# A pre-norm transformer block: a new order of projections between attention tiles, and the first feed-forward chunk directly behind the last attention values

## The diff under test

Five things change. The list `FILL` is reordered, so that broadcasts stand between other pieces, and the layer-norm steps are hung on other pieces; the pieces are dealt so that after a one-tick piece a pair of tiles gets no further one in the longer chunks. On TensorE, two tiles' values come ahead of the pieces. The transposes of feed-forward chunk 0 (from `z2` in memory) are done as pieces of the last attention chunk. The first feed-forward chunk starts right behind the last values, and the last chunk's broadcasts, output projections and layer norms are placed behind its hidden blocks (`TAIL`, `TAIL_DVE`, `TAIL_ACT`). For that the buffers of the feed-forward part lie elsewhere, and its weights are loaded in other portions.

```diff
-FILL = [... """q4 q5 q6 q7 k4 nq1 b0 b1 k5 b2 b3 k6 b4 b5 k7 b6 b7 v4 nk1 w0 w1
-v5 v6 s1 v7 t0 t1 t2 t3 w2 w3 q0 q1 q2 q3 w4 w5 k0 nq0 k1 k2 k3 w6 w7 v0 nk0 v1 v2 s0 v3""".split()]
+FILL = [... """q4 q5 q6 q7 b0 k4 nq1 k5 b1 k6 b2 k7 b3 v4 nk1 v5 s1 v6 b4 v7 b5
+t0 b6 t1 b7 t2 t3 w0 w1 q0 q1 w2 w3 q2 q3 k0 w4 w5 nq0 k1 k2 k3 w6 w7 v0 nk0 v1 v2 s0 v3""".split()]
...
+TAIL = {0: "b0 b1", 1: "b2 b3 b4", 2: "b5 b6 b7", 3: "w0 w1", 6: "w2 w3", 9: "w4 w5", 12: "w6 w7"}
+TAIL_DVE = {0: "b0 b1", 1: "b2 b3 b4", 2: "b5 b6 b7", 3: "w0 w1", 4: "a0", 6: "x0 w2 w3", 7: "s0 a1",
+            9: "z0 x1 w4 w5", 10: "s1 a2", 12: "z1 x2 w6 w7", 13: "s2 a3", 15: "z2 x3", 16: "s3", 18: "z3"}
+TAIL_ACT = {5: "f0", 8: "g0 f1", 11: "g1 f2", 14: "g2 f3", 17: "g3"}
...
+def order(g):
+    if g != NCH - 1:
+        return FILL
+    rest = [x for x in FILL if x[0] != "t"]
+    at = {j: [("t", i)] for i, j in enumerate((("b", 5), ("w", 0), ("w", 2), ("w", 4)))}
+    return [y for x in rest for y in [x] + at.get(x, [])]
...
+                at, pos = at + 1, 0
+                if n == 1 and every > 0 and ntiles(g) > 4:
+                    break
...
                     scores(step)
                     scores(step + 1)
-                    for kind, i, lo, hi in portion:
-                        fill(g, kind, i, lo, hi)
                     if step >= 2:
                         values(step - 2)
                         values(step - 1)
+                    for kind, i, lo, hi in portion:
+                        fill(g, kind, i, lo, hi)
             for t in range(NSTEP - 2, NSTEP):
                 values(t)
-            for kind, i, lo, hi in PORTIONS[NCH][0]:
-                fill(NCH, kind, i, lo, hi)
...
-            for i in range(4):
-                turn(0, i)
             for c in range(NCH):
-                pe.wait_ge(S.tev, 4 * (c + 1))
+                if c == 0:
+                    all_emptied(GROUP_NO[NCH - 1, "t", 3])
+                else:
+                    pe.wait_ge(S.tev, 4 * c)
...
                     last.then_inc(S.umm, 1)
+                    if c == 0:
+                        for kind, i in named(TAIL.get(hc, "")):
+                            fill(NCH, kind, i, 0, TICKS[kind])
...
-                    elif hc == 0:
-                        v.wait_ge(S.z2d, 4 * NCH)
-                    v.tensor_tensor(hb[:, hc, :], sg[hc % 2][:], ubank[hc % 2],
+                    v.tensor_tensor(hb[hc][:], sg[hc % 2][:], ubank[hc % 2],
                                     ALU.mult).then_inc(S.hm, 1)
+                    if c == 0:
+                        for kind, i in named(TAIL_DVE.get(hc, "")):
+                            tail(kind, i)
```

More of the change, by code:

```diff
@@ L26 @@
 NPB = 4
-FILL = [(x[:-1], int(x[-1])) for x in """q4 q5 q6 q7 k4 nq1 b0 b1 k5 b2 b3 k6 b4 b5 k7 b6 b7 v4 nk1 w0 w1
-v5 v6 s1 v7 t0 t1 t2 t3 w2 w3 q0 q1 q2 q3 w4 w5 k0 nq0 k1 k2 k3 w6 w7 v0 nk0 v1 v2 s0 v3""".split()]
+FILL = [(x[:-1], int(x[-1])) for x in """q4 q5 q6 q7 b0 k4 nq1 k5 b1 k6 b2 k7 b3 v4 nk1 v5 s1 v6 b4 v7 b5
+t0 b6 t1 b7 t2 t3 w0 w1 q0 q1 w2 w3 q2 q3 k0 w4 w5 nq0 k1 k2 k3 w6 w7 v0 nk0 v1 v2 s0 v3""".split()]
 TICKS = {"q": 8, "k": 8, "v": 8, "w": 8, "b": 1, "nq": 1, "nk": 1, "t": 4, "s": 1}
[L36 to L45, removed]
+LN1_STAT = {("q", 3): (2, 0), ("k", 3): (2, 1), ("q", 5): (1, 2), ("k", 6): (1, 3)}
+LN1_R = {("k", 0): (2, 0), ("w", 6): (2, 1), ("q", 6): (1, 2), ("k", 7): (1, 3)}
+LN1_Z = {("w", 4): (2, 0), ("w", 7): (2, 1), ("q", 7): (1, 2), ("v", 4): (1, 3)}
+LN3_A = {("q", 0): 0, ("q", 2): 1, ("nq", 0): 2, ("v", 0): 3}
+LN3_R = {("q", 0): 0, ("q", 2): 1, ("nq", 0): 2, ("v", 0): 3}
+LN3_X = {("q", 1): 0, ("q", 3): 1, ("k", 1): 2, ("v", 1): 3}
+LN2_S0 = {("w", 2): 0, ("k", 0): 1, ("k", 2): 2, ("v", 2): 3}
+LN2_S1 = {("w", 3): 0, ("w", 4): 1, ("k", 3): 2, ("s", 0): 3}
+LN2_R = {("w", 3): 0, ("w", 4): 1, ("k", 3): 2, ("s", 0): 3}
+LN2_Z = {("q", 2): 0, ("w", 5): 1, ("w", 6): 2, ("v", 3): 3}
+TAIL = {0: "b0 b1", 1: "b2 b3 b4", 2: "b5 b6 b7", 3: "w0 w1", 6: "w2 w3", 9: "w4 w5", 12: "w6 w7"}
+TAIL_DVE = {0: "b0 b1", 1: "b2 b3 b4", 2: "b5 b6 b7", 3: "w0 w1", 4: "a0", 6: "x0 w2 w3", 7: "s0 a1",
+            9: "z0 x1 w4 w5", 10: "s1 a2", 12: "z1 x2 w6 w7", 13: "s2 a3", 15: "z2 x3", 16: "s3", 18: "z3"}
+TAIL_ACT = {5: "f0", 8: "g0 f1", 11: "g1 f2", 14: "g2 f3", 17: "g3"}
 SEMS = """d_cf d_gb d_cb d_ce d_xin d_xr0 d_xr1 d_xr2 d_x1s0 d_x1s1 d_x1s2 d_z2s d_wo d_zi0 d_zi1
@@ L94, in here @@
 def here(g, kind, i):
+    if kind == "t" and g == NCH - 1:
+        return True
     return 0 <= chunk_of(g, kind, i) < NCH
@@ L101, in normed, with named, ticks @@
     return 1 <= g <= NCH
+def named(text):
+    return [(x[0], int(x[1:])) for x in text.split()]
+def order(g):
[4 more added lines that the diff above has]
+    return [y for x in rest for y in [x] + at.get(x, [])]
+def ticks(g, kind, i):
+    return TICKS[kind] if here(g, kind, i) else min(2, TICKS[kind])
 def portions(g):
-    items = [(k, i, TICKS[k]) for k, i in FILL]
+    items = [(k, i, ticks(g, k, i)) for k, i in order(g)]
     if g < 0 or g >= NCH:
@@ L109, in portions @@
     steps = [width(g, tau)[0] + 100 for _ in range(8) for tau in range(ntiles(g))]
-    total, every = sum(n for _, _, n in items), sum(steps)
-    out, done, at, pos, before = [], 0, 0, 0, 0
+    left, every = sum(n for _, _, n in items), sum(steps)
+    out, at, pos = [], 0, 0
     for m in range(0, len(steps), 2):
-        done += steps[m] + steps[m + 1]
-        goal = -(-total * done // every)
+        room = -(-left * (steps[m] + steps[m + 1]) // every)
+        every -= steps[m] + steps[m + 1]
         duo = []
-        while at < len(items) and goal > before + pos:
+        while at < len(items) and room > 0:
             k, i, n = items[at]
-            take = min(n - pos, goal - before - pos)
+            take = min(n - pos, room)
             duo.append((k, i, pos, pos + take))
-            pos += take
+            pos, room, left = pos + take, room - take, left - take
             if pos == n:
-                at, pos, before = at + 1, 0, before + n
+                at, pos = at + 1, 0
+                if n == 1 and every > 0 and ntiles(g) > 4:
+                    break
         out.append(duo)
@@ L130, in ended @@
 def ended(g, m):
-    return [(kind, i) for kind, i, lo, hi in PORTIONS[g][m] if hi == TICKS[kind]]
+    return [(kind, i) for kind, i, lo, hi in PORTIONS[g][m] if hi == ticks(g, kind, i)]
 def on_act(g, kind):
     return kind in ("q", "k", "v") and (g < 0 or g % 4 < 2 or (g % 4 == 2 and kind == "v"))
-GROUPS = [(g, k, i) for g in range(-1, NCH + 1) for k, i in FILL if here(g, k, i)]
+GROUPS = [(g, k, i) for g in range(-1, NCH + 1) for k, i in order(g) if here(g, k, i)]
 GROUP_NO = {key: f + 1 for f, key in enumerate(GROUPS)}
@@ L226, in build_program @@
     spots = ([2048 * i for i in (0, 1, 2, 3, 8, 9, 10, 11, 16, 17, 18, 19)]
-             + [2048 * i for i in (4, 5, 6, 7, 12, 13, 14, 15, 20, 21, 22, 23)] + [131072 + 2048 * i for i in range(4)]
+             + [2048 * i for i in (4, 5, 6, 7)] + [2048 * i for i in (12, 13, 14, 15)]
+             + [2048 * i for i in (20, 21, 22, 23)] + [131072 + 2048 * i for i in range(4)]
              + [65536 + 1024 * e for e in (0, 8, 2, 4, 12, 14, 22, 26)]
[L229 to L232, removed]
+             + [98304 + 1024 * e for e in (0, 2, 8, 10, 12, 14, 16, 18)] + [139264, 139264 + 2048]
+             + [65536 + 1024 * e for e in (16, 6, 18, 28)] + [139264 + 4096]
+             + [65536 + 1024 * e for e in (24, 10, 20, 30)]
+             + [98304 + 1024 * e for e in (4, 6, 20, 22, 24, 26, 28, 30)] + [139264 + 6144]
+             + [49152 + 2048 * i for i in range(8)])
     fw = [at("fw%d" % i, [128, D], BF16, spots[i]) for i in range(72)]
     wg, wu, wd = fw[0:48:2], fw[1:48:2], fw[48:72]
[L235 to L239, removed]
+    hspots = ([147456 + 1024 * i for i in range(8)] + [202752 + 1024 * i for i in range(8)]
+              + [163840 + 1024 * i for i in range(8)])
+    hb = [at("hb%d" % i, [128, 512], BF16, hspots[i]) for i in range(NHC)]
+    z2t = [at("z2t0", [128, 8, 512], BF16, 176128), at("z2t1", [128, 8, 512], BF16, 155648)]
+    sg = [at("sg%d" % i, [128, 512], F32, 211968 + 2048 * i) for i in range(2)]
+    zi = [at("zi%d" % i, [128, D], BF16, 172032 + 2048 * i) for i in range(2)]
     mask = cb[:, 0:128]
@@ L407, in fill @@
                 elif kind == "t":
-                    if lo == 0:
+                    if lo == 0 and g == NCH - 1:
+                        pe.wait_ge(d_zi[i % 2], n("zi%d" % (i % 2), 16))
+                    elif lo == 0:
                         pe.wait_ge(S.zd, 4 * (g + 1) + i + 1)
                     tb = bank[:].bitcast(BF16)
+                    src = zi[i % 2][:] if g == NCH - 1 else zb[:, i, :]
                     for dc in range(2 * lo, 2 * hi):
                         last = pe.transpose(tb[:, 128 * dc:128 * dc + 128],
-                                            zb[:, i, 128 * dc:128 * dc + 128], ident)
```

(159 more changed lines are left out.)

## The computation

```python
# x: (16, 2048, 1024); 16 heads of 64; hidden size 3072
x = x + attn(layernorm(x))          # eps 1e-5
x = x + ffn(layernorm(x))

def attn(x):                        # q, k, v: x @ Wq, x @ Wk, x @ Wv per head
    scores = where(causal, q @ k.T / 8, -inf)
    heads = softmax(scores) @ v
    y = x + heads @ Wo
    return layernorm(y, eps=1e-3) * gamma + beta

def ffn(x):                         # weights are integers, scaled by 1/127
    h = silu(x @ w_gate.T) * (x @ w_up.T)
    return h @ w_down.T
```

## Baseline

| | before |
|---|---|
| time, median of 3 runs | 2197.48 us (2196.49 to 2199.64) |
| the profiled execution's own time | 2194.59 us |
| its span on the slowest core | 2193.0 us |
| TensorE matmul busy | 1988.0 us, 91% |
| ScalarE busy | 857.8 us, 39% |
| VectorE busy | 782.0 us, 36% |
| TensorE busy, 1100 to 1120 / 1120 to 1140 / 1140 to 1160 us | 12.23 / 7.38 / 0.00 us |
| granted TensorE clock in these three stretches | 0.76 / 0.76 / 0.50 |
| TensorE busy, 400 to 600 us / 1200 to 1400 us | 181.44 / 198.63 us |

### Profiler output for the unedited kernel

How to read it: one execution, slowest core, us unless ns; L and a number is a source line. 1 busy time by engine, 2 the same in 40 slices (tenths; PEclk the granted TensorE clock), 3 DMA queues, 4 the chain that set the end, 5 groups by cost and what they waited for, 6 DMA issues and landing times.

```text
span 2193.0 us, 37125 instructions; the slowest of 8 cores (2184.9 to 2193.0 us)
## 1 busy us (share of the span) xinstructions
PE 1988.0 (91%) x13344; PEld 910.2 (42%) x13344; DVE 782.0 (36%) x1328; ACT 857.8 (39%) x1199; POOL 281.7 (13%) x270
## 2 busy tenths in 40 slices
PE   4989889899888989998747999999999999999999
PEld 2444334343343434333313444444444444444444
DVE  3336546455585755533471112111111111111121
ACT  1556667777545666678802111011111111111110
POOL 5222213112131211224140000000000000000000
PEclk8999999999999999999967999999999999999999
DMA  9601201111121210145692020200102020110201
GB/s 191 116 20 55 83 27 62 49 35 54 49 88 59 70 57 26 59 73 103 143 185 75 1 96 1 72 25 35 63 1 96 1 73 25 37 60 1 92 1 48
DMA packets 48127, 131.80 MB, mean 60 GB/s; under 512 B 5328, under 2 KB 5584, under 8 KB 47952
## 3 DMA queue, kind: packets, MB, share of 16 engines
q1 hardware_dynamic: 32688, 101.80, 13.4%
q0 software_dynamic: 15264, 27.62, 8.2%
HBM read 115.07 MB, written 41.94 MB: 72 GB/s over the span
## 4 chain that ended last, share of the span: by engine, by line
PE 80%; issue 6%; ACT 5%; DVE 5%; DMA 3%; POOL 1%; ACTq 0%; DVEq 0%; SPq 0%; POOLq 0%
PE p L352 17%; PE s L499 15%; PE s L505 15%; PE p L517 15%; PE s L429 6%; PE p L450 5%; PE p L455 4%; ACT pb L788 3%; DMA wv_s<-wv 1%; ACT vb L744 1%; POOL xr L858 1%; DVE small L530 1%; PE p L485 1%; DMA z<-z2b 1%; DVE pb L686 1%
## 5 line engine op out<-in xcount | busy, mean ns | idle before, releaser
L788 ACT ACTIVATE pb<-s,small 128x1024 bf16<-128x1024 f32 (+3 forms) x640 | 594.1, 982 | 276.8 <-PE s L429 276.0
L499 PE MATMUL s<-z2t,fw 128*128 128x512 bf16 x1536 | 364.5, 380 | 11.0 <-ACT z2t L799 11.0
L505 PE MATMUL s<-z2t,fw 128*128 128x512 bf16 x1536 | 363.5, 380 | 0.0
L517 PE MATMUL p<-fw,hb 128*128 128x512 bf16 x1536 | 336.3, 379 | 0.0
L703 DVE TENSOR_TENSOR hb<-sg,s 128x512 bf16<-128x512 f32 x192 | 131.9, 687 | 566.9 <-PE s L505 566.9
L814 ACT ACTIVATE sg<-s 128x512 f32<-128x512 f32 x192 | 114.6, 597 | 541.0 <-PE s L499 541.0
L450 PE MATMUL p<-pb,vb 128*64 128x512 bf16 (+3 forms) x1280 | 227.4, 353 | 24.0 <-DVE pb L686 12.6
L499 PEld LDWEIGHTS s<-z2t,fw 128*128 128x128 bf16 x1536 | 150.0, 98 | 192.6 <-issue 13.9
L505 PEld LDWEIGHTS s<-z2t,fw 128*128 128x128 bf16 x1536 | 150.5, 98 | 182.0 <-issue 1.4
L455 PE MATMUL p<-pb,cb_s 128*64 128x512 bf16 (+3 forms) x1280 | 222.6, 351 | 0.0
L517 PEld LDWEIGHTS p<-fw,hb 128*128 128x128 bf16 x1536 | 149.5, 98 | 176.2
(11 more groups left out here) (62 smaller groups left out, 1320.3 us busy)
## 6 DMA issues: line engine op xcount, KB each, us to landing
xr<-x SPq DMA_DIRECT2D x35, 512.0 KB, 4.3
x<-xr SPq DMA_DIRECT2D x32, 512.0 KB, 3.4
xf<-x SPq DMA_DIRECT2D x32, 512.0 KB, 3.3
o<-xf SPq DMA_DIRECT2D x32, 512.0 KB, 2.6
xin<-x SPq DMA_DIRECT2D x29, 512.0 KB, 3.3
z<-z2b SPq DMA_DIRECT2D x32, 256.0 KB, 2.3
zi<-z SPq DMA_DIRECT2D x32, 256.0 KB, 3.6
fw<-wg POOLq DMA_DIRECT2D x24, 256.0 KB, 17.1
```

Of the source, the lines that this page charges most:

```text
L499: last = pe.matmul(gbank[hc % 2], wg[hc][:, 128 * dc:128 * dc + 128], z2t[c % 2][:, dc, :], start=(dc == 0), stop=(dc == 7))
L505: last = pe.matmul(ubank[hc % 2], wu[hc][:, 128 * dc:128 * dc + 128], z2t[c % 2][:, dc, :], start=(dc == 0), stop=(dc == 7))
L517: last = pe.matmul(dbank[j % 2][:], hb[:, hc, 128 * t:128 * t + 128], wd[hc][:, 512 * half:512 * half + 512], start=(hc == 0), stop=(hc == ...
L788: a.activation(pb[step % NPB][:, :, 0:w], spair[step % 2][:, :, 0:w], ACT.Exp, bias=bias[g % 2][:, pr:pr + 1], scale=0.125).then_inc(S.ex, 1)
```

## Forecast, written ahead of the run

The prediction took the join between attention and feed-forward, and attention itself, to bound the kernel: 2197.5 - 58.7 (join) + 4 (layer norms) - 4 (banks 20 less masks 16) = 2139 us, range 2110 to 2172.

## On the chip

Run time went up by 4.9%.

| | before | after |
|---|---|---|
| time | 2197.48 us (first three runs) | 2306.53 and 2307.39 us |
| ratio to before | 1 | 1.0493, interval 1.0476 to 1.0510 |
| the profiled execution's own time | 2194.59 us | 2306.53 us |
| its span on the slowest core | 2193.0 us | 2304.9 us |
| start of the values of attention's last two tiles | 1093.20 us | 1262.26 us |

The kernel is 4.9% slower, about 108 us.

The account below looks back on a forecast made before the run.

Parts of the forecast that it names:

- The join: Between attention's last values matmul and the first feed-forward gate matmul: the 75.7 us there shrink by 58.7 us.
- layer norms that get in the way: Layer norms must now fit between the first feed-forward chunk's multiplications; called tight and charged 4 us.
- The banks: In attention, TensorE waits for ScalarE to empty projection banks (19.3 us on values' projections); perhaps 20 us return.
- The masks: Attention's values lose the projections' cover; mask (0.29 us) queues on VectorE behind a filled bank (0.69 us); charged 16 us.
- the sentence on the other side: In attention, nearly all 128 diagonal tile pairs wait 0.69 us before their mask, adding 88 us: 2211 us; slower 0.07.

## Review

### Why the prediction was wrong

**Main cause.** On TensorE the values of two tiles now follow the scores directly. Their masks, and the copy that frees the accumulator at the end of a head pair, are operations of VectorE that stand in its queue behind the emptying of the pieces just computed and behind the layer-norm steps hung on these. Before, TensorE computed the next pieces in that time; now it waits. The waits for masks went from 12.6 to 113.0 us and those for copies from 10.8 to 57.4 us, and attention grew by 169.1 us. Three runs show it: with the old order on TensorE and all the rest of the change, the kernel took 2134.6 us instead of 2307; with the new order kept and only the masks and copies moved ahead on VectorE, 2147.7 us; with the new order alone put into the old kernel, 2329.5 us, 6.0% slower than it was.

**The join: right behind the last values, a little less as a whole.** The forecast said that the 75.7 us between the last values and the first gate shrink by 58.7 us, less 4 us for layer norms that get in the way. Behind the last values 57.2 us were won. Put alone into the old kernel, the join gave 46.4 us, since attention, which the forecast had taken as unaffected by it, ended 15.1 us later: a transpose in the last chunk waited 9.9 us for rows from memory, and the four transposes now run there (two times 1.87 us in the old kernel's trace, which the forecast's sum had dropped with the gap).

**The banks: right in kind, not in the time.** The forecast expected some 20 us from banks emptied in time. The wait for ScalarE's emptying of the values' projections fell from 19.3 to 5.9 us. But with TensorE's old order and the rest of the change, attention ended only 4.2 us earlier than in the old kernel (1088.95 instead of 1093.20 us): waits of scores for exponentials were 33.3 us there instead of 17.0, those for masks 20.0 instead of 12.6. Against the join alone that kernel is 16 us faster (2134.6 and 2150.5 us), and 9.9 us of it is the wait for rows from memory, which the new list avoids.

**The masks: the step that failed.** The mechanism was named: the values lose the cover of the pieces, and the mask queues on VectorE behind a filled bank. It was charged at 16 us, with one emptying of 0.69 us in front of the mask; even the sentence on the other side stopped at 88 us, and 2211 us. Three things were wrong in that. First, one wait was left out: the copy of a finished pair of heads, 46.6 us of the growth. Second, the queue held more than one bank's emptying. In one place of the trace, an emptying of 0.75 us came with 0.69 us of statistics, then 0.21 and 2.36 us of layer norm; the 68 waits for masks averaged 113.0 / 68 = 1.7 us, the longest 6.0 us. With the layer-norm steps hung on the last piece moved behind the masks and copies the kernel took 2249 us, with the emptying behind them too 2148 us: 58 us for the first, 102 us for the second. Third, the emptying has a wait of its own in front of it, for TensorE to finish the piece (3.16 us in that place). So the mask couldn't begin before that piece ended, although its data were there 8 us before it began, and TensorE stood still for 2.70 us of that time and up to the values. What counted was the mask's place in the queue and not its own duration.

The Trainium skill, "TensorE: Matmul & The Clock Gate", section "Architectural detail: the array is 16× 32×32, not 1× 128×128", says that VectorE's queue is strictly first in, first out. The trace agrees: masks ready at 702.7 us began at 710.90 us, behind all that was issued ahead of them.

**Where the 169.1 us went, and what stays open.** The waits for masks and copies grew by 147 us and other waits shrank, so that TensorE stood still for 127.5 us more in attention. The remaining 41.6 us are longer busy time for nearly the same number of matmuls (7948 and 7967 in the traces), at a granted clock of 0.94 instead of 0.99. A few us of it are the four transposes. Most of it went with the waits: with TensorE's new order kept and the masks and copies moved ahead, the busy time up to the last values was 915.7 us instead of 944.3, at a clock of 0.98. It wasn't shown why the changed dealing of the pieces costs 24 us with the old list, nor which part of the change makes the new order dearer in the changed kernel (172 us) than in the old one (133 us).

### What to carry to other kernels

When an instruction of the busiest engine is moved up, look at what it waits for in the queue of the other engines, not only at how long that takes: its producer can be as late as everything ahead of it in that engine's program, waits included. If the order is changed on one engine, change it on its partners too; here moving the masks and copies ahead by one step gave 159 us back. Bundled changes can hide each other: the join alone won 46 us and the order alone lost 133 us, and the time showed only what all parts together did, 108 us lost.

### What the runs showed of the hardware that was not expected

TensorE's clock was lower in the kernel with many short stalls, although each was 6.1 us at most: from 400 to 600 us the granted clock was 0.93 with 160.66 us busy, and before the change 0.99 with 181.44 us busy. The Trainium skill, "TensorE: Matmul & The Clock Gate", section "What's actually happening", says that activity is what releases the throttle; these two rows agree, in that the stretch with more idle time had the lower clock. Two other rows of the kernel before don't stand in that order: 1.00 with 174.85 us busy from 600 to 800 us, 0.97 with 183.80 from 800 to 1000 us. So in these rows the busy share alone doesn't give the clock.

And a small read can be slow at a bad moment. In the kernel with the join alone a read of 256 KB of `z2` took 2.9 us at the median from issue to landing, but the two issued at 1013 us took 10.4 us at the median, and one of them held TensorE for 9.9 us. Beside them eight loads of feed-forward weights of the same size took 9.2 and 10.5 us; that these loads were the reason wasn't tried.
